# Cross-attention with layer norm: all scores of a batch ahead of the older batch's product, late context pairs turned by DMA, and a new tail

### What does this kernel compute?

```python
q = x @ Wq + bq                    # x: 16 x 512 x 512
k = ctx @ Wk + bk                  # ctx: 16 x 120 x 256
v = ctx @ Wv + bv
w = softmax((q @ k.T) / sqrt(512), axis=tokens)   # over the 512 tokens, for each of the 120 keys
y = w @ v + x
out = (y - mean(y)) * rsqrt(var(y) + 1e-6) * gamma + beta   # over the 512 features
```

### Which lines change?

- TensorE: context_g comes first in a step, then the transposes of x around v, then all four parts of the scores, then all four products of the batch one older. Banks of the products are permuted.
- ScalarE, VectorE and GpSimd have their lists reordered: batch s-1 has its residuals, statistics and normalisation in the same step as the softmax of batch s.
- Context pairs 4 to 7 are scaled and split as rows, and then turned by one DMA transpose each, two to three steps ahead of use; ctxT has four slots, ctxD four.
- The factor 1/sqrt(512) moves into gT and the key row; the softmax bias takes one small operation less.
- Tail: products of batch 15 come behind all products of 14; batch 14's units 0 and 1 get beta from TensorE by an identity matmul instead of from GpSimd; the means move to ScalarE; keep_warm matmuls are gone, two fill matmuls are there; stores are single units in a new order.

```diff
+    BY_PE = 4
+    def split_step(pair):
+        return 2 * pair - 5
-        ctxT = sb("ctxT", [P, 3, 2, LC, 2 * M], F16)
+        ctxT = sb("ctxT", [P, BY_PE, 2, LC, 2 * M], F16)
+        ctx_part = sb("ctx_part", [P, 2, 2, 2, L], F16)
+        ctxD = sb("ctxD", [P, PAIRS - BY_PE, 2, 2, LC, P], F16)
-        y_first = (a_ps[:], xT_flat[0], xT_flat[1], b_ps[:])
+        y_first = (xT_flat[0], xT_flat[1], a_ps[:], b_ps[:])
-        by_pe = ((B - 2, 2, a_ps[:]), (B - 2, 3, xT_flat[0]), (B - 1, 0, xT_flat[1]))
+        by_pe = ((B - 2, 2, xT_flat[0]), (B - 2, 3, xT_flat[1]), (B - 1, 0, a_ps[:]), (B - 2, 0, b_ps[:]),
+                 (B - 2, 1, xT_flat[0]))
...
+                for pair in range(BY_PE, PAIRS):
+                    if split_step(pair) == b + 2:
+                        sp.wait_ge(ctx_low, pair + 1)
+                        sp.dma_start_transpose(ctxD[:, pair - BY_PE].rearrange("p i h c m -> p (i h c) m"),
+                                               ctx_part[:, pair % 2].rearrange("m i h l -> m (i h l)"))\
+                            .then_inc(ctxD_in[pair - BY_PE], 16)
-            for b, first, end in ((B - 2, 2, 3), (B - 2, 3, 4), (B - 1, 1, 2), (B - 1, 2, 3), (B - 2, 0, 2)):
+            for b, j in ((B - 2, 2), (B - 1, 1), (B - 2, 3), (B - 1, 2), (B - 1, 0), (B - 1, 3)):
...
# TensorE
             for s in range(1, B):
                 pe.wait_ge(x_in[s % XRING], 16 * (s // XRING + 1))
+                if s < B - 2:
+                    context_g(s // 2 + 1, s % 2 if s > 1 else 0, cg_ps)
                 turn_x(s, 0)
                 turn_x(s, 1)
-                if s < B - 2:
-                    context_g(s // 2 + 1, s % 2 if s > 1 else 0, cg_ps)
-                else:
-                    context_v(s)
+                context_v(s if s > 1 else 0)
                 turn_x(s, 2)
                 turn_x(s, 3)
                 if s == 1:
-                    context_v(0)
                     context_g(1, 1, b_ps)
-                elif s < B - 2:
-                    context_v(s)
-                scores(s, 0, 2)
-                product(s - 1, 0)
-                product(s - 1, 1)
-                if s % 2 == 1 and (s + 3) // 2 < PAIRS:
-                    pe.wait_ge(ctx_in_sem[(s + 3) // IN_GROUP], 16)
+                scores(s, 0, EC)
+                if s in (1, 3):
+                    pe.wait_ge(ctx_in_sem[1], 16)
                     turn_ctx((s + 3) // 2)
-                product(s - 1, 2)
-                product(s - 1, 3)
                 if s == 1:
                     context_v(1)
-                scores(s, 2, EC)
+                for j in range(RJ):
+                    product(s - 1, j)
...
             pe.wait_ge(beta_in, 16)
-            for n in range(2):
-                pe.wait_ge(y_done, RJ * (B - 2) + n + 1)
-                beta_row(n)
-            keep_warm(14, cg_ps)
+            pe.wait_ge(y_done, RJ * (B - 2) + 1)
+            beta_row(0)
             for j in range(RJ):
                 product(B - 1, j)
+            pe.wait_ge(y_done, RJ * (B - 2) + 2)
+            beta_row(1)
+            pe.wait_ge(centered, centers_before(B - 2) + 1)
+            beta_row(2)
+            pe.wait_ge(centered, centers_before(B - 2) + 2)
+            for _ in range(2):
+                pe.matmul(b_ps[:], ones[0:1, :], beta_all[0:1, :], start=True, stop=True)
+            beta_row(3)
             times_rstd(0)
             times_rstd(1)
-            pe.wait_ge(centered, centers_before(B - 2) + 2)
-            beta_row(2)
-            keep_warm(12, b_ps)
             times_rstd(2)
+            as_it_is(3)
+            pe.wait_ge(last_out[0][2], 1)
+            beta_row(4)
+            as_it_is(4)
...
# ScalarE, one step, and the tail
+            for s in range(1, B - 1):
+                y, new = s - 1, s + 1
+                exponential(s)
...
+                square(y, 0)
+                square(y, 1)
+                probs_to_high(s)
+                copy_xT(new, 0)
+                copy_xT(new, 1)
+                square(y, 2)
+                if new < B - 2:
+                    copy_g(new // 2 + 1, new % 2, cg_ps)
+                copy_xT(new, 2)
+                copy_xT(new, 3)
+                for pair in range(BY_PE, PAIRS):
+                    if split_step(pair) == s:
+                        ctx_rows_to_high(pair)
+                v_to_high(new)
+                for j in range(pool_units(y)):
+                    normalise(y, j)
...
             exponential(B - 1)
+            square(B - 2, 0)
             probs_to_high(B - 1)
+            for j in range(1, RJ):
+                square(B - 2, j)
+            mean_of(B - 2)
+            for j in range(RJ - 1):
+                square(B - 1, j)
+            mean_of(B - 1)
+            square(B - 1, RJ - 1)
+            for j in range(pool_units(B - 2)):
+                normalise(B - 2, j)
             diagonal(0)
             diagonal(1)
             diagonal(2)
+            for n in range(len(by_pe)):
+                copy_out(n)
+            for j in range(2):
+                act.wait_ge(last_out[0][j], 1)
+                act.dma_start(out[B - 2].rearrange("(p j) e -> p j e", j=RJ)[:, j:j + 1],
+                              obuf[:, (B - 2) % ORING, j:j + 1]).then_inc(act_stored, 16)
...
# VectorE, one step, and the tail
+            for s in range(1, B - 1):
+                y, new = s - 1, s + 1
+                softmax_bias(s)
...
                 residual(y, 0)
                 residual(y, 1)
+                softmax_scale(s)
...
                 residual(y, 2)
                 residual(y, 3)
+                probs_to_low(s)
+                statistics(y)
+                center(y, RJ - 1, y + 1)
...
+                copy_v(new)
...
+                rescale(y, RJ - 1)
...
+                v_to_low(new)
             softmax_bias(B - 1)
+            residual(B - 2, 0)
+            residual(B - 2, 1)
             softmax_scale(B - 1)
+            residual(B - 2, 2)
+            probs_to_low(B - 1, 0, T // 2)
+            probs_to_low(B - 1, T // 2, T)
+            residual(B - 2, 3)
             for j in range(RJ):
                 residual(B - 1, j)
+            center(B - 2, 2, centers_before(B - 2) + 1)
+            center(B - 2, 3, centers_before(B - 2) + 2)
             for j in range(RJ):
                 center(B - 1, j, centers_before(B - 1) + j + 1)
             for j in range(1, RJ):
                 rescale(B - 1, j)
```

More of the change, by code:

```diff
@@ L177, in y_home @@
             return y_bank(b, j) if b == B - 1 or j >= pool_units(b) else obuf[:, b % ORING, j, :]
[L179 removed]
+        by_pe = ((B - 2, 2, xT_flat[0]), (B - 2, 3, xT_flat[1]), (B - 1, 0, a_ps[:]), (B - 2, 0, b_ps[:]),
+                 (B - 2, 1, xT_flat[0]))
+        by_diag = by_pe[:3]
         def center_home(b, j):
[L183 removed]
+            return obuf[:, b % ORING, j, :] if any((b, j) == unit[:2] for unit in by_diag) else y_home(b, j)
         def scores_bank(b):
@@ L232, in cross_attention @@
         ctx_low = sem("ctx_low")
+        ctx_zeroed = sem("ctx_zeroed")
+        ctxD_in = [sem(f"ctxD_in{p}") for p in range(PAIRS - BY_PE)]
         v_done = sem("v_done")
@@ L312, in _ @@
                     load_x(b + XRING + 2)
-            for b, first, end in ((B - 2, 2, 3), (B - 2, 3, 4), (B - 1, 1, 2), (B - 1, 2, 3), (B - 2, 0, 2)):
-                sp.wait_ge(last_out[b - B + 2][first], 1)
-                sp.dma_start(out[b].rearrange("(p j) e -> p j e", j=RJ)[:, first:end], obuf[:, b % ORING, first:end])\
+            for b, j in ((B - 2, 2), (B - 1, 1), (B - 2, 3), (B - 1, 2), (B - 1, 0), (B - 1, 3)):
+                sp.wait_ge(last_out[b - B + 2][j], 1)
+                sp.dma_start(out[b].rearrange("(p j) e -> p j e", j=RJ)[:, j:j + 1], obuf[:, b % ORING, j:j + 1])\
                     .then_inc(last_stored, 16)
@@ L356, in context_g @@
             def context_g(pair, half, ps):
-                pe.wait_ge(ctx_low, pair + 1)
+                if pair < BY_PE:
+                    pe.wait_ge(ctx_low, pair + 1)
+                else:
+                    pe.wait_ge(ctxD_in[pair - BY_PE], 16)
+                    if half == 0:
+                        pe.wait_ge(g_copied, EC * pair)
                 if half == 1 and pair > 0:
@@ L367, in context_g @@
                     for n, (c, of_w, of_ctx) in enumerate(steps):
-                        mm = pe.matmul(ps[:, i * 2 * M:(i + 1) * 2 * M], qk_part[:, of_w, c, e * P:(e + 1) * P],
-                                       ctxT[:, pair % 3, of_ctx, c, :], start=(n == 0), stop=(n == len(steps) - 1))
+                        if pair < BY_PE:
+                            moving, at = ctxT[:, pair, of_ctx, c, :], ps[:, i * 2 * M:(i + 1) * 2 * M]
+                        else:
+                            moving = ctxD[:, pair - BY_PE, :, of_ctx, c, 0:M]
+                            at = ps[:, i * 2 * M:(i + 1) * 2 * M].rearrange("p (i m) -> p i m", m=M)
```

(150 more changed lines are left out.)

49 lines of the change are left out of this document (17 added, 32 removed).

### Where does the old version spend its time?

The page is one execution under the profiler, slowest core; times in us unless marked ns, Lnnn a source line. Parts: engine busy times, 40 slices in busy tenths (PEclk is TensorE's granted clock), DMA queues, the critical chain, the costliest instruction groups (busy, mean ns, idle before and its releaser), DMA issues. The chain is left out here.

```text
span 202.0 us, 3389 instructions
## 1 busy us (share of the span) xinstructions
PE 192.2 (95%) x1041; PEld 122.9 (61%) x1041; DVE 165.4 (82%) x398; ACT 164.2 (81%) x337; POOL 143.4 (71%) x163
## 2 busy tenths in 40 slices
PE   6999999999999999999999999999999999999960
PEld 5899584656666565748574757475656655644330
DVE  0589888899898887978698987698988898989890
ACT  2655697799878988999798979897989988998930
POOL 1010000079969999999898978998798999999970
PEclk9999999999999999999999999999999999999998
DMA  6999993410455384529365556355545651313357
GB/s 185 302 402 300 226 344 144 138 71 15 208 203 201 130 286 196 195 83 349 135 200 230 174 242 195 146 178 238 195 172 208 209 211 52 156 79 131 156 202 266
DMA packets 9133, 39.14 MB, mean 194 GB/s; under 512 B 796, under 2 KB 2716, under 8 KB 5276
## 3 DMA queue, kind: packets, MB, share of 16 engines
q1 hardware_dynamic: 8828, 38.41, 53.3%
q10 hardware_dynamic: 288, 0.52, 0.7%
HBM read 22.15 MB, written 16.78 MB: 193 GB/s over the span
## 5 line engine op out<-in xcount | busy, mean ns | idle before, releaser
L992 POOL TENSOR_TENSOR obuf<-obuf,gamma_all 128x512 f32<-128x512 f32 x44 | 55.7, 1288 | 8.5 <-ACT obuf L578 8.3
L419 PE MATMUL s_ps<-xT,gT 128*120 128x512 f32 x128 | 60.0, 592 | 0.0
L997 POOL TENSOR_TENSOR obuf<-obuf,beta_all 128x1024 f32<-128x1024 f32 (+1 forms) x29 | 53.3, 1839 | 0.1
L578 ACT ACTIVATE obuf<-obuf,shift,rstd 128x512 f32<-128x512 f32 x44 | 34.1, 811 | 7.3 <-POOL shift L1024 7.2
L543 ACT ACTIVATE xT<-xT_ps 128x512 f32<-128x512 f32 x64 | 36.0, 589 | 3.2 <-PE xT_ps L389 3.2
L419 PEld LDWEIGHTS s_ps<-xT,gT 128*120 128x120 f32 x128 | 23.1, 183 | 19.9 <-issue 16.0
L389 PEld LDWEIGHTS xT_ps<-ident,xbuf 128*128 128x128 f32 x256 | 29.3, 141 | 9.4 <-issue 8.5
L389 PE MATMUL xT_ps<-ident,xbuf 128*128 128x128 f32 x256 | 33.8, 273 | 0.3 <-DVE obuf L779 0.3
L572 ACT ACTIVATE square_junk<-obuf,y_sum 128x512 f32<-128x512 f32 x44 | 31.3, 712 | 0.9
L379 PE MATMUL v_ps<-wv_part,ctxT 128*120 128x512 f16 x96 | 23.3, 379 | 0.0
L408 PE MATMUL xT_ps<-v_part,prob_part 120*128 120x512 f16 x90 | 22.8, 379 | 0.0
(11 more groups left out here) (168 smaller groups left out, 308.3 us busy)
## 6 DMA issues: line engine op xcount, KB each, us to landing
xbuf<-in_x SPq DMA_DIRECT2D x16, 1024.0 KB, 4.9
out<-obuf SPq DMA_DIRECT2D x14, 1024.0 KB, 3.9
ctx_nat<-in_ctx SPq DMA_DIRECT2D x4, 480.0 KB, 16.4
wq_nat<-in_L_xattn_Wq SPq DMA_DIRECT2D x2, 512.0 KB, 5.2
out<-obuf SPq DMA_DIRECT2D x4, 256.0 KB, 2.5
wk_nat<-in_L_xattn_Wk SPq DMA_DIRECT2D x1, 512.0 KB, 3.8
wv<-in_L_xattn_Wv SPq DMA_DIRECT2D x1, 512.0 KB, 10.9
out<-obuf ACTq DMA_DIRECT2D x2, 256.0 KB, 3.7
```

The lines of the kernel that those rows point to most:

```text
L419: mm = pe.matmul(scores_bank(b), gT[:, b // 2 % 2, e, b % 2 * M:(b % 2 + 1) * M], xT[:, e, :], start=(e == 0), stop=(e == EC - 1))
L578: act.activation(obuf[:, b % ORING, j, :], obuf[:, b % ORING, j, :], ACT.Identity, bias=shift[:, b % 2, j:j + 1], scale=rstd[:, b % 2, j:j ...
L992: pool.tensor_tensor(obuf[:, b % ORING, j, :], obuf[:, b % ORING, j, :], gamma_all[:], ALU.mult)\
L997: pool.tensor_tensor(obuf[:, b % ORING, first:end, :], obuf[:, b % ORING, first:end, :], beta_all[:].unsqueeze(1).broadcast_to([P, end - f ...
```

### How long did it take before?

| | |
|---|---|
| median of 3 | 203.78 us |
| profiled execution, its time | 203.84 us |
| its span | 202.0 us |
| TensorE busy | 192.2 us (95%) |
| VectorE busy | 165.4 us (82%) |
| ScalarE busy | 164.2 us (81%) |
| GpSimd busy | 143.4 us (71%) |
| matmuls of the scores (L419) | 128 records, 60.0 us |
| context transposes (L352) | 32 records, from 12.2 to 141.1 us |
| mean granted clock of TensorE | 0.996 |

### Did it help?

Run time went up by 4.3%.

| | before | after |
|---|---|---|
| median, us | 203.78 | 212.94 (212.47 to 213.27, 4 runs) |
| ratio | 1 | 1.0434 (95% interval 1.0406 to 1.0462) |
| profiled execution, its time, us | 203.84 | 213.27 |
| its span, us | 202.0 | 211.0 |
| TensorE busy, us | 192.2 | 198.6 |

What follows compares the result with a forecast made beforehand. TensorE was taken to set the pace in the repeating part. Removed transposes (1.6 us) and batch 14's products moved behind the last scores (2.6) were nearly all eaten by the tail: 203.78 - 0.6 = 203.2 us, range 200.8 to 205.3.

Steps and rivals of the forecast that it cites:

- faster: Whole kernel: a time more than 0.3% below the kernel before, chance 0.5; within 0.3% had 0.17, slower 0.33.
- Step 1: Repeating part: TensorE sets the pace, so dropping four context pairs' transposes, 0.41 us each, gives 1.6 us.
- Step 2: Repeating part: scores end one full batch ahead of their product; xT copies finish about 1 us before TensorE needs them.
- The prediction's way to slower: Repeating part: ScalarE makes TensorE wait some 0.2 us in each of fourteen batches, ending at 205.8 us; slower had chance 0.33.
- Step 3: Tail: from 187.5 us TensorE runs ten fp32 matmuls of 512 columns, each under 1.0 us, 8.7 us together, to 196.2.
- Step 4: Tail: batch 14's residuals and centerings, ten matmuls and late stores use up nearly all the head start, leaving 0.6 us gain.
- head start: End of the repeating part: the last scores end at about 179.0 us instead of 183.2, from 1.6 and 2.6 us.

### Why was the prediction wrong?

The forecast was 203.2 us (200.8 to 205.3, "faster" likeliest), the measurement 212.94 us against 203.78 before. Two steps failed, one in the loop and one in the tail, and each was measured by undoing it alone. In the loop VectorE waits for a late operation of ScalarE and then holds TensorE up (3.4 us back when that operation alone is moved forward). In the tail TensorE's clock falls to half while it runs matmuls with weights of one row (about 3 to 4.4 us back when these weights alone get 128 rows). Milestones below are the starts of VectorE's maximum over the scores, one per batch.

**Step 1: TensorE sets the pace, so four context pairs less to transpose (0.41 us each) save 1.6 us.** The price was right: between the first and the last maximum TensorE is busy for 155.6 us where it turns all pairs and for 154.0 us in the run with the four turned by DMA and ScalarE's operation moved forward. The kernel before is busy for 158.1 us there, and less the forecast 1.6 and the 2.6 of one batch's products that is 153.9. The premise held for the kernel before. It did not hold in the changed kernel, because of the next step.

**Step 2: "the new orders I expect to hold". This failed.** The slack was estimated for the softmax and the copies of xT, in a plain step, and not for the four steps in which the context rows are split for the DMA turn. There ScalarE's list has the high half of the rows behind its last copy of xT, and VectorE's has the low half, which needs the high one, ahead of its copy of v. VectorE stood for 8.1 us in four waits, and its own operation took 1.36 us instead of 0.74 us, as it fell beside a long GpSimd operation. The residuals came late, and TensorE's transposes, which in the new bank order write where those products lay, waited up to 1.4 us. Moving nothing but ScalarE's high half forward by a few instructions brought 212.94 down to 209.57 us, 3.4 us, and the way from the first to the last maximum from 159.2 to 156.0 us. The place of a ScalarE operation of 0.75 us thus took back twice the 1.6 us forecast for the DMA turn. Giving all pairs back to TensorE left the time at 212.87 us and the loop at 159.6 us: there TensorE waited 3.5 us for VectorE's low half of the turned context instead. The prediction's way to slower (TensorE waits 0.2 us for ScalarE in each of fourteen batches) had the right kind of cause and the wrong place: it was a chain from ScalarE through VectorE in four batches. (Fourteen times 0.2 us on top of 203.2 are 206.0, not the 205.8 that it gave.)

**Step 3: the tail has ten fp32 matmuls in a row, "each a little under 1.0 us", 8.7 us in all. The chain was right and its price was wrong.** They took 12.8 us, because TensorE's granted clock fell from 1.00 to 0.50 (its lower level) from about 196 to 203 us. The price came from a matmul of the kernel before at a clock of 1.00. That kernel's tail had 26 transposes of 128 rows between its few one-row matmuls; the change takes them out and puts two one-row matmuls in. TensorE was busy all the time at the low clock, so a busy share couldn't warn. Giving the rows of beta and the fill weights of 128 rows, 127 of them zero, kept the clock at 1.00, made the ten matmuls 8.8 us, which is the forecast 8.7, and brought 212.94 to 208.59 us, 4.4 us. In the profiles the way from the last maximum to the end fell from 25.1 to 22.1 us, 3.0 us; the rest of the difference between the profiles is an earlier start, which isn't that edit's doing, so the clock's share lies between about 3 and 4.4 us. Filling the idle time of 1 us in front of the ten with transposes didn't keep the clock up: in that run (212.69 us) it fell with TensorE busy throughout. The Trainium skill, "TensorE: Matmul & The Clock Gate", section "What's actually happening", says that only two levels, 1.2 and 2.4 GHz, are granted; the windows of 1.00 and 0.50 here agree, and the values between them are windows that hold a change.

**Step 4: the tail eats nearly all of the head start.** The length of the tail held once the clock was kept up. With both repairs (ScalarE's high half forward, 128-row weights, and ten transposes in the idle time ahead of the ten matmuls) the tail from the last maximum to the end is 22.1 us; the prediction had 201.4 - 179.0 = 22.4 us behind the last scores, which end at most 0.4 us ahead of that maximum. Before, it was 18.4. So the products and residuals of batch 14, which moved into the tail, cost what was forecast. One reading in that sum is off: a last copy that ends at 197.0 us is 1.2 us behind the earlier stores at 195.84, not 0.5, which would have made the forecast 0.7 us longer. The tail of the changed kernel itself also lost the 3 us of step 3, so it took more than the head start.

**The rest.** With both repairs the kernel takes 205.83 us, 1.9 us above the kernel before (203.94 measured beside it) and 2.6 above the forecast. Of the 2.6, the loop holds about 1.6: 156.0 us from the first to the last maximum against the 154.4 that the forecast implied (158.6 - 1.6 - 2.6), of which 1.0 us is TensorE's wait for ScalarE's copies of xT. The late start of GpSimd's first all-reduce is in that run's profile too (13.3 us instead of 11.4, which makes the first maximum 1.3 us later than before). That profile is the slowest of eleven executions (206.57 us), so how much of the rest the start explains is open.

The main causes of the measured 9.2 us are therefore two of like size: TensorE's clock at half speed in the tail (about 3 to 4.4 us, removed by 128-row weights alone) and VectorE's wait for ScalarE's late high half (3.4 us, removed by that move alone). Both removed, 7.1 us are gone. What is left, in that run's profile against the kernel before, is a tail longer by 3.7 us and a first maximum later by 1.3 us, against a loop shorter by 2.6 us.

### What carries over to other kernels?

When work is moved off the engine that sets the pace, follow each new hand-over through the lists of both helper engines and compare where it stands in each: the waiting one must come later in time, also in the few steps that differ from the others. When a tail's matmuls are priced from a trace, look at what kept the clock up there, and look at the rows of their weights; a fill that looks as long as the one it replaces may not do the same. Read the granted clock in windows of a microsecond or two for the tail, as a mean of 0.98 over the kernel hid 4 us in ten matmuls.

### What did the runs show of the hardware?

- With matmuls of one-row weights nearly back to back, TensorE's clock fell to 0.50 though the engine was busy in the whole of 190 to 206 us; with 128-row weights, the same columns and an idle time of 1.2 us, it stayed at 1.00. The stretch at 0.50 lasted 3 to 10 us in the five profiles that had one.
- With sixteen transposes of 128x128 in place of two one-row matmuls, TensorE did nothing but these from 193.5 to 196.9 us, at a clock of 0.50, and the clock was back at 1.00 at about 196.8 us.
- A VectorE operation on 120x512 elements with both inputs in SBUF took 1.36 to 1.57 us beside a GpSimd operation of 1.26 to 1.27 us, and 0.74 us beside GpSimd's short ones.
- A DMA transpose of 128x1024 fp16 elements took 3.1 us from issue to landing, and TensorE never waited for one.
- GpSimd's first all-reduce started either some 0.3 us after its input or 2.0 to 2.3 us after it, in kernels with the same front part.
